# A three-pass graph kernel: one gather tile moved from SyncE's row loads to POOL, POOL's gathers tied to TensorE's progress, and the setup block merged into the first pass

### Which function is being tuned?

```python
def _gine_conv(x, src, dst, e, W1, b1, W2, b2):
    msg = jax.nn.relu(x[src] + e)
    agg = jax.ops.segment_sum(msg, dst, num_segments=x.shape[0])
    h = x + agg
    h = jax.nn.relu(h @ W1 + b1)
    h = jax.nn.relu(h @ W2 + b2)
    return h

# _L0_gnn_ref: two of these, e from the one-number edge weight
e = jax.nn.relu(edge_attr @ W_l0 + b_l0) @ W_l1 + b_l1
h = jax.nn.relu(_gine_conv(x, src, dst, e, W00, b00, W01, b01))
h = jax.nn.relu(_gine_conv(h, src, dst, e, W10, b10, W11, b11))

# _L1_gnn_ref: _mlp is relu(h @ W + b), normalized over all rows
node_feat = _mlp(x, W_node, b_node, g_node, beta_node)
edge_feat = _mlp(edge_attr, W_edge, b_edge, g_edge, beta_edge)
message = jnp.concatenate([x[row], x[col], edge_feat], axis=1)
message = _mlp(message, W_msg, b_msg, g_msg, beta_msg)
agg = jax.ops.segment_sum(message, col, num_segments=node_feat.shape[0])
return agg + node_feat

# reference
x = _layernorm(x + _L0_gnn_ref(x, ...))
x = _layernorm(x + _L1_gnn_ref(x, ...))
```

### What does the change do?

POOL gathers the last tile of every fourth slab too, and SyncE's row loads and their index load are gone. In rounds 5 to 30 of the first pass, and 2 to 30 of the other two, POOL waits twice in every chunk: ahead of its first tile until TensorE has finished the sums (`seg`) of the chunk five back, and ahead of its third until TensorE has finished the product (`pre`) of the chunk two back. The earlier rounds have no such wait. The preparation block is gone: its instructions, kept as methods, stand at the head of each engine's stream in the first pass's block, whose window loops POOL and SyncE begin once a signal `set_fits` has come. A memset of POOL's at the end of the second pass goes to VectorE's start of that pass. `inside`, a scratch tile, is bf16 where it was f32.

```diff
-FAR_J, FAR_T = V - 1, T - 1
-FAR_PLACES = V - 1
-FAR_LOAD = 8
...
-def group_tiles(g, j=None):
-
+def group_tiles(g):
     first, last = GROUPS[g]
-    return CHUNKS[first][0], sum(CHUNKS[last]) - (1 if j == FAR_J and g == len(GROUPS) - 1 else 0)
+    return CHUNKS[first][0], sum(CHUNKS[last])
 
...
+        class Preparation:
...
+            def gathers(self, gp, s):
                 for j in range(EARLY):
                     gp.wait_ge(early[f"idx{j}"], 16)
                     for g in range(len(GROUPS)):
                         for t in range(*group_tiles(g)):
                             gather(gp, a["x_rows"], early_got[j], early_idx[j], t, early[f"got{j}{g}"])
 
-            @block.sync
-            def _(sp):
...
+            def store_near(self, sp, s):
+                near_b = self.near_b
+                sp.wait_ge(s["set_near"], 32)
                 sp.dma_start(near, near_b[:]).then_inc(early["nearout"], 16)
-                sp.wait_ge(early["nearout"], 16)
-
...
+                v.drain().then_inc(s["set_fits"], 1)
...
+                NEAR = 5 if split_edges else 2
...
+                        go(v.memset(sums[C:C1, :], 0.0))
...
-                def zero_counts(gp):
-                    gp.memset(sums[C:C1, :], 0.0).then_inc(s["zero_counts"], 1)
-                    gp.wait_ge(s["zero_counts"], 1)
-
                 def gpsimd_end(gp):
                     if stats:
-                        zero_counts(gp)
                         gp.wait_ge(s["e_a"], len(ENDS))
                         gp.memset(sums[0:C, NPAD - END * STEP:NPAD], 0.0).then_inc(s["e_clear"], 1)
...
-                    def far_idx_load(k):
-
-                        sp.dma_start(far_idx[:], a["src_t"][bass.ds(k * V + FAR_J, 1), :, FAR_T], allow_slow_non_contiguous=True).then_inc(s["faridx"], 16)
-
-                    def far_rows(k, place):
-
-                        lo, hi = P * place // FAR_PLACES, P * (place + 1) // FAR_PLACES
-                        if place == 0:
-                            sp.wait_ge(s["faridx"], 16 * (k + 1))
-                            if not opening(k):
-                                sp.wait_ge(s["add"], Q * k)
-                            sp.nop(nofuse=True)
-                        for at in range(lo, hi, FAR_LOAD):
-                            n = min(FAR_LOAD, hi - at)
-                            _, nodes = nc.values_load_multi_w_load_instructions(
-                                far_idx[0:1, at:at + n], engines=(mybir.EngineType.SP,), min_val=0, max_val=NPAD - 1,
-                                skip_runtime_bounds_check_because="src holds node numbers")
-                            for i, node in enumerate(nodes):
-                                sp.dma_start(got[FAR_J][at + i:at + i + 1, FAR_T * C:(FAR_T + 1) * C],
-                                             table[bass.ds(node, 1), :]).then_inc(s["far"], 16)
-
...
                     def body(k, late, final=False):
-                        far_idx_load(k)
                         if split_edges:
                             load_piece(sp, k)
                             if opening(k):
@@ -1228,8 +1205,6 @@
                                 load_features(sp, (k - START) * PAIRS + j // U)
                             next_idx(k, j, final)
                             slab_rows(k, j)
-                            if j > 0:
-                                far_rows(k, j - 1)
                         if split_edges:
                             store_parts(sp, k)
                     phases(sp, ITERS - 1, START, body)
@@ -1276,7 +1251,17 @@
                             v.wait_ge(s["ecut"], 4 * k + 2 * i + 2)
 
                 def gpsimd_windows(gp):
-                    def body(k):
+                    def close(k, q, i):
+
+
+                        if i == 0:
+                            gp.wait_ge(s["seg"], Q * k + q - 4)
+                            gp.nop(nofuse=True)
+                        elif i == 2:
+                            gp.wait_ge(s["pre"], Q * k + q - 1)
+                            gp.nop(nofuse=True)
+
+                    def body(k, near=False):
                         for j in range(V):
                             for g, (_, end) in enumerate(GROUPS):
                                 if not opening(k):
@@ -1286,9 +1271,15 @@
                                 gp.nop(nofuse=True)
                                 if split_edges and opening(k) and j < EARLY:
                                     continue
-                                for t in range(*group_tiles(g, j)):
+                                for i, t in enumerate(range(*group_tiles(g))):
+                                    if near:
+                                        close(k, NC_ * j + g, i)
                                     gather(gp, table, got[j], idx[j], t, s[f"got{j}{g}"])
-                    repeat(gp, ITERS, body)
+                    body(0)
+                    with gp.Fori(1, NEAR) as k:
+                        body(k)
+                    with gp.Fori(NEAR, ITERS) as k:
+                        body(k, near=True)
 
...
-                                t0, t1 = group_tiles(g, j)
+                                t0, t1 = group_tiles(g)
                                 v.wait_ge(s[f"got{j}{g}"], 16 * (t1 - t0) * (k + 1))
-                                if j == FAR_J and g == len(GROUPS) - 1:
-                                    v.wait_ge(s["far"], 16 * P * (k + 1))
...
                     if split_edges:
+                        prep.loads(sp, s)
                         sp.dma_start(w_f[:], a["w_nat"].rearrange("o p i -> (o p) i")).then_inc(s["wf"], 16)
                         for to, src in hid_loads:
                             sp.dma_start(to[:], src).then_inc(s["hf"], 16)
+                        prep.store_near(sp, s)
                         for to, src in consts:
                             sp.dma_start(to[:], src).then_inc(s["const"], 16)
+                        sp.wait_ge(s["nearout"], 16)
+                        sp.wait_ge(s["set_fits"], 1)
+                        sp.nop(nofuse=True)
                     if stats:
                         sp.dma_start(y[:], a["x_tiles"]).then_inc(s["x"], 16)
                         sp.dma_start(w_hid0_at, w_hid0_rows).then_inc(s["whid"], 16)
@@ -1610,10 +1602,16 @@
 
                 @block.gpsimd
                 def _(gp):
+                    if split_edges:
+                        prep.gathers(gp, s)
+                        gp.wait_ge(s["set_fits"], 1)
+                        gp.nop(nofuse=True)
                     both(gp, gpsimd_windows, gpsimd_general)
 
                 @block.tensor
                 def _(pe):
+                    if split_edges:
+                        prep.products(pe, s, base_bank, count_bank)
                     if last:
                         pe.wait_ge(s["f_in"], 2)
                         pe.matmul(ps["f"][0][:, 0:C], spread[:], w_msg_e[:], start=True, stop=False)
@@ -1629,10 +1627,13 @@
                 @block.scalar
                 def _(act):
                     if split_edges:
+                        prep.load_ones(act, s)
                         act.wait_ge(s["wf"], 16)
                         for bank, at in cuts:
                             act.copy(bank, w_f[:, at]).then_inc(s["wx"], 1)
                             act.copy(w_p[0][:, at], w_f[:, at]).then_inc(s["wp0"], 1)
+                        prep.load_cols(act, s)
+                        act.wait_ge(s["set_ones"], 32)
                         act.wait_ge(s["wx"], len(cuts))
                         for i in (1, 2):
                             for c, (bank, at) in enumerate(cuts):
@@ -1651,6 +1652,8 @@
 
                 @block.vector
                 def _(v):
+                    if split_edges:
+                        prep.windows(v, s, base_bank, count_bank)
                     prepare(v)
                     both(v, vector_windows, vector_general)
                     if last:
```

More of the change, by code:

```diff
@@ L291, in split, with __init__ @@
                     done()
[L294 to L312, removed]
+        class Preparation:
+            def __init__(self, where):
+                self.dst_i = sb("dst_i", [P, S * T], I32, where)
+                self.dst_n = sb("dst_n", [S, T * P], I32, where)
+                self.near_f = sb("near_f", [S, T * P], F32, where)
+                self.inside = sb("inside", [P, T * P], BF16, where)
+                self.heads = sb("heads", [1, HEADS], I32, where)
+                self.heads_s = sb("heads_s", [S, NC_], I32, where)
+                self.head_s = sb("head_s", [S, NC_], F32, where)
+                self.head_f = sb("head_f", [1, HEADS], F32, where)
+                self.base_f = sb("base_f", [1, S], F32, where)
+                self.due = sb("due", [1, S], F32, where)
+                self.ahead = sb("ahead", [1, S], F32, where)
+                self.near_b = sb("near_b", [S, T * P], BF16, where)
+            def gathers(self, gp, s):
```

(76 more changed lines are left out.)

### What did one profiled run look like?

How to read it: one execution, slowest core, us unless ns; L and a number is a source line. 1 busy time by engine, 2 the same in 40 slices (tenths; PEclk the granted TensorE clock), 3 DMA queues, 4 the chain that set the end, 5 groups by cost and what they waited for, 6 DMA issues and landing times. The chain is left out here.

```text
span 20511.7 us, 195475 instructions
## 1 busy us (share of the span) xinstructions
PE 9556.3 (47%) x34164; PEld 6799.3 (33%) x34164; DVE 7552.5 (37%) x15603; ACT 4963.2 (24%) x11020; POOL 9073.7 (44%) x9633
## 2 busy tenths in 40 slices
PE   3444444444454554555555555634344434443444
PEld 2333333333333333333333333422233323322333
DVE  3232223232232333333333333434344444443445
ACT  1121212122121222222222222222222222222223
POOL 4444444444444444444444444344444444444443
PEclk9999999999998555555555555555555555555555
DMA  2111111111111111111111111111111111111111
GB/s 61 30 28 31 29 31 29 31 29 31 30 29 40 31 31 30 32 33 33 32 33 32 33 33 32 29 34 29 31 30 30 30 30 30 29 29 31 29 29 33
DMA packets 615379, 650.24 MB, mean 32 GB/s; under 512 B 446921, under 2 KB 447402, under 8 KB 613947
## 3 DMA queue, kind: packets, MB, share of 16 engines
q0 software_dynamic: 306528, 471.44, 10.9%
q1 hardware_dynamic: 256342, 144.36, 2.9%
q10 hardware_dynamic: 51712, 27.54, 0.5%
HBM read 604.73 MB, written 39.43 MB: 31 GB/s over the span
## 5 line engine op out<-in xcount | busy, mean ns | idle before, releaser
L1314 PE MATMUL ps_pre<-w_e,conv_hid 97*128 97x96 f32 x12896 | 3281.4, 434 | 3688.8 <-issue 2145.0
L1314 PEld LDWEIGHTS ps_pre<-w_e,conv_hid 97*128 97x128 f32 x12896 | 2878.0, 327 | 4421.1 <-issue 4029.8
L1314 PE MATMUL ps_pre<-last_w_q,last_hid 128*128 128x96 f32 x6448 | 1628.1, 432 | 2747.0 <-issue 1720.4
L268 POOL DMA_INDIRECT early_got<-p_rows,early_idx x1612 | 1520.7, 943 | 2441.8 <-issue 1449.0
L268 POOL DMA_INDIRECT early_got<-h_rows,early_idx x1612 | 1521.4, 944 | 2190.8 <-issue 1414.2
L1314 PEld LDWEIGHTS ps_pre<-last_w_q,last_hid 128*128 128x128 f32 x6448 | 1440.3, 327 | 3132.6 <-issue 2479.4
L638 DVE TENSOR_TENSOR ps_pre<-ps_pre,early_got 128x384 f32<-128x384 f32 x1302 | 698.0, 536 | 4808.9 <-remote 2284.1
L268 POOL DMA_INDIRECT early_got<-in_x_rows,early_idx x1612 | 1525.0, 946 | 1952.6 <-issue 1243.7
L579 ACT ACTIVATE conv_part<-ps_pre 128x384 bf16<-128x384 f32 x1736 | 815.9, 470 | 5996.6 <-DVE ps_pre L638 3514.7
L268 POOL DMA_INDIRECT conv_got<-h_rows,early_idx x1581 | 1491.5, 943 | 1604.5 <-issue 1383.6
L268 POOL DMA_INDIRECT last_got<-p_rows,early_idx x1581 | 1492.0, 944 | 1530.7 <-issue 1530.4
(11 more groups left out here) (255 smaller groups left out, 11507.6 us busy)
## 6 DMA issues: line engine op xcount, KB each, us to landing
conv_got<-in_x_rows SPq DMA_DIRECT2D x3968, 0.4 KB
conv_got<-h_rows SPq DMA_DIRECT2D x3968, 0.4 KB
last_got<-p_rows SPq DMA_DIRECT2D x3968, 0.4 KB
conv_row<-ea_parts SPq DMA_DIRECT2D x372, 84.5 KB
last_row<-ea_parts SPq DMA_DIRECT2D x372, 84.5 KB
early_got<-in_x_rows,early_idx POOLq DMA_INDIRECT x1612
early_got<-h_rows,early_idx POOLq DMA_INDIRECT x1612
early_got<-p_rows,early_idx POOLq DMA_INDIRECT x1612
```

The costliest lines, as they stand in the source:

```text
L268: gp.indirect_dma_start(to[:, t * C:(t + 1) * C], None, table, bass.IndirectOffsetOnAxis(index[:, t:t + 1], 0)).then_inc(sem, 16)
L1314: mm = pe.matmul(ps["pre"][q % 2][:, t * C:(t + 1) * C], hid[q % 2][0:P if last else C1, t * P:(t + 1) * P], w_q[j % U][:, c * C:(c + 1) * ...
```

### What were the times without the change?

| | |
|---|---|
| time, median of 3 runs | 20690.47 us (20690.3 to 20700.37) |
| time of the profiled execution | 20513.53 us |
| its span | 20511.7 us |
| busy: PE, PEld, DVE, ACT, POOL | 47%, 33%, 37%, 24%, 44% |
| POOL gathers issued | 9579 (three passes), 943 to 946 ns each |
| SyncE's row loads | 3 x 3968, 0.4 KB each |
| moved over the span | 31 GB/s |
| granted clock of TensorE | 1.00 in the first pass, 0.50 from about 6.5 ms on |

### What was expected?

The prediction took POOL's long bursts, in turn with the computing they hold back, as the bound. 84 paced rounds at 50.6 us saved each took 4250 us off 20690 us: 16440 us, range 14600 to 19400 us.

### Faster or slower?

The edit saved 27.3% of the run time.

The changed kernel takes 15049.22 us (15044.72 to 15052.78), against 20690.39 us before: ratio 0.7271, 95% interval 0.7262 to 0.728, 5641 us less. It is faster, further than the 16440 us forecast and inside the range.

A forecast was written before the change was run, and what follows sets the result against it.

The forecast's parts named there:

- The kernel is bound by POOL's bursts in turn with the computing they hold back, not by bandwidth: First pass: one round of 104 tiles takes 209.8 us, about 129 us of POOL issuing and some 80 us of pauses.
- The pacing is the larger effect: POOL's gather loop: issuing at most a few tiles ahead of TensorE shortens starved stretches; 50.6 us off each paced round.
- A paced round takes 130 us of issuing and 40 us of pauses, 170 us: POOL's paced rounds: floor 104 x 1.25 = 130 us plus 40 us of pauses, against a mean round of 220.6 us.
- The 40 us: Pauses put on a paced round's issuing floor, taken as half of those before the change.
- the sum: Whole run: 84 of 93 rounds paced, 84 x 50.6 us is 4250 us off 20690 us, giving 16440 us.
- the 4250 forecast: Whole run: predicted saving in us from 84 paced rounds at 50.6 us each.
- The way to the other side: Paced gathers stop others regardless of spacing and landings are exposed: 3 us more per round, about 21000 us; slower 0.15.
- The merged preparation is worth tens of us at most: Start of the first pass: moving the preparation into that pass's block saves tens of us at most.

### Why the time fell by 27%, and what the prediction had right

Words used here: one round of the loop gathers 104 tiles, and POOL (GpSimd) issues one gather of 128 rows for each. Four slabs of 26 tiles make a round, and chunks of four tiles a slab. The pacing is the change's two waits in each chunk, by which POOL goes on only when TensorE has come near.

**The main cause.** The change cuts POOL's long bursts of gathers into short ones. While POOL issues gathers without a break, the other engines nearly stop after the first few tiles. Before, POOL issued 26 or 51 tiles in a row (34.7 on average between 3000 and 4620 us) and then stood still for 23 to 33 us while the others caught up, so that issuing and computing added up instead of overlapping. After, bursts are about 8 tiles long, with pauses of 2 to 3 us. Shown directly: the changed kernel with nothing altered but its waits, one for each slab of 26 tiles in place of two in each chunk of four, took 19546 us against 15049. So 4496 of the 5641 us went again, though the row loads stayed out.

**What made the bursts long.** SyncE's 128 single-row loads in each round, by holding up the index loads that stood behind them. Here is SyncE before the change, a portion of them and the index load behind it, and then POOL's next gather:

```profile
3007.05 76.61 SPq L1213 DMA_DIRECT2D conv_got<-in_x_rows  x42
3084.38 0.36 SPq L265 DMA_DIRECT2D early_idx<-in_src_t  x1
```

```profile
3086.74 0.94 POOL L268 DMA_INDIRECT early_got<-in_x_rows,early_idx  x1 [23.36 <-DMA early_idx<-in_src_t]
```

The index load leaves 0.7 us after the last row load, and POOL issues 2.4 us after that. By then VectorE has added all of the slab's chunks but the last, the half one, whose add follows at once:

```profile
3087.27 0.37 DVE L638 TENSOR_TENSOR ps_pre<-ps_pre,early_got 128x192 f32<-128x192 f32 x1 [0.48 <-PE ps_pre L1314]
```

So the buffer is free and POOL issues its 26 tiles without a break. Moving only the index loads to POOL, with every row load kept, took the time to 17255 us (one run); taking the row loads out alone, to 16094 us. With the index loads moved, one pause of 16 to 23 us was left in each round. In the one followed in the trace TensorE had waited 25 us for the slab's rows of the hidden layer, which stood behind the same loads.

**Which part is worth what.** The row loads out alone: 4554 us. The pacing alone: 3520 us. Both: 5641 us, 2433 us less than the sum, as both shorten the same bursts. Once the pacing is in, taking out the row loads gives 2111 us (17160 to 15049). Once the row loads are out, POOL is held by full buffers and gets short bursts by itself (8.7 tiles); the pacing then gives 1064 us, only 97 of them in the first pass. Why it gives more in the later passes was not tested. The merged preparation, with the moved memset and the bf16 scratch tile: nothing (16114 us with them and 16094 us without, neither paced).

Point by point:

- *The kernel is bound by POOL's bursts in turn with the computing they hold back, not by bandwidth.* Right. It was read from TensorE's 0.66 busy us in 20 us of issuing against 18.8 in 25 us of pause, and from register steps of SyncE of 702 against 37 ns. With rows of 32 bytes in place of 384 the time stayed at 20702 us (one run) and the steps at 700 ns. The Trainium skill, "DMA: Bandwidth & Descriptors", section "SWDGE vs HWDGE vs iDMA", says that descriptors of DMAs issued from GpSimd are computed by its code and written to rings in SBUF. The unchanged time with a twelfth of the bytes is consistent with that being the load, and no run here tells whether the making, the writes, the reads of the rings, the packets or something else holds the others up.
- *The pacing is the larger effect.* This is the step that failed. The prediction said that the index loads stand behind the 128 row loads in SyncE's order, but gave the removal of the row loads no price: it booked every saved microsecond on the pacing. Alone the removal is worth 4554 us, more than the pacing's 3520, and beside the other part 2111 against 1064. The trace had the sign: before the change each of POOL's bursts between 2870 and 3420 us began 2 to 3 us after an index load.
- *A paced round takes 130 us of issuing and 40 us of pauses, 170 us.* Mis-sized. A round took 104 x 1.505 = 156 us in the first pass, 26 us of it pauses; over all passes 15049 / 93 = 162 us. The 40 us were half of the old pauses, a guess with no row behind it. With the pacing alone on the old kernel, the only part that the sum priced, rounds were 166 to 177 us in the middle of the first pass, and the gain was 3520 us, less than the 4250 forecast. So it was in part luck that the total came as near as 16440 us to 15049: too much was booked on the pacing, and the part without a price more than made up for it.
- *The way to the other side: every gather stops the others for its own length however it is spaced.* Refuted. In the changed kernel TensorE is busy 8.2 of 9.7 us beside a burst of 8 tiles. The cost of a gather depends on how many came just before it.
- *The merged preparation is worth tens of us at most.* It held: no gain was measured.

The Trainium skill, "Perfetto Trace Analysis", section "DMA Optimizations", says that balancing DMAs over the engines that can issue them may help where descriptor generation is the bottleneck. In this case that did harm: one tile of 104, issued by SyncE as single rows, saved POOL 1.25 us in a round and cost 49 us (4554 / 93). Three quarters of it came back when only the index loads were moved out from behind the rows. The measurement decides here.

### What carries over to other kernels?

When two engines' busy stretches exclude each other in a trace, look at how long the blocking engine's bursts are before counting its operations: cut into short bursts, tied to the progress of what it starves, the same work overlapped here. And before a queue is given cheap small transfers, list what stands behind them in its program order. An index load of 0.36 us behind 50 to 77 us of row loads set the pace of everything that it fed.

### What did the hardware show that was not expected?

- Steps of SyncE's sequencer that touch no data (register moves, register arithmetic) took some 700 ns beside back-to-back gathers and 29 to 37 ns without them. With a twelfth of the bytes gathered they still took 700 ns.
- The slowing has an onset. In a burst of 8 tiles TensorE kept its pace (busy 8.2 of 9.7 us). In a burst of 26, in the changed kernel with one wait in a slab, VectorE's adds came 1.9 and 6.4 us after its start and then only after 15 and 15 us more. A burst of 12 tiles in the changed kernel (3021.3 to 3036.0 us) already held one add back: it came 11.4 us after the one before, where 3.5 us is the undisturbed step. What gives out after the first tiles was not settled. The Trainium skill, "Runtime: NRT & Kernel Launch", section "Instruction fetch mechanics", says that each engine's sequencer fetches its instructions in blocks through a DMA queue of its own into a small buffer, and that a taken branch out of it stalls. Steps of 700 ns without operands would fit a fetch that is held up, but no run here separates it from a stall of semaphores or registers.
